# A recommender tower on one core: a contiguous copy of the dense features, a later third layer, nine one-hot slots and a new order of the gathered rows

## The chip, the cores and the metric

The kernel runs on one core of a Trainium2 chip. The metric is the time of one execution on the device, in microseconds; the number that counts is the median of timed runs. Besides, one execution is recorded by the hardware profiler, and all rows below are of that one. The core has TensorE (matrix products and transposes, writing to PSUM), VectorE, ScalarE, GpSimd (POOL in the rows) and SyncE, which run at the same time and meet at semaphores. PE is TensorE's matmuls, PEld its weight loads, DVE VectorE, ACT ScalarE, SP SyncE, PEclk the clock granted to TensorE as a part of its full 2.4 GHz.

## The reference

There are 2048 samples with 128 dense features each, and 26 tables of rows of 128 numbers (12 tables have 1000 rows, the others 1250 to 125000). For each sample

```
e = stack(table_i[ids[:, i]] for i in 26 tables)        # 2048 x 26 x 128
c = concat([dense, e])                                  # 27 features of 128
g = c @ c^T for each sample, upper triangle without diagonal: 351 pairs
h = concat([dense, 351 pairs, dense])                   # 607 inputs
y = relu(relu(h @ W1 + b1) @ W2 + b2) @ W3              # 512, 256, 1
```

All is float32. Since dense stands twice in h, the kernel adds the two parts of W1 once and uses their sum.

## The kernel before

**Tiling.** The samples are 16 tiles of 128, and four tiles are a block of 512 (blocks 0 to 3). Everything on TensorE works with samples along the free dimension, so each feature has to come as a 128 x 512 piece of `emb`, with features interleaved: a pair of samples has 59 words.

**Two ways to a table row.** Eleven of the tables of 1000 rows are held on chip as `table_hl`, each split into a high and a low part, and are looked up by one-hot products. A lookup k has 8 chunks of 128 table rows. For each chunk VectorE compares the ids (`lids`) with row numbers and makes a one-hot tile `hot` (L536, 128x512), and TensorE multiplies it by the high and the low part (L363, L364). A step `look` is half a lookup, 4 chunks, 8 matmuls. ScalarE copies the result to `emb` (L459, `look_out`). There are 11 lookups in a block, 44 in all. The other 15 tables are gathered by GpSimd (L340), one indirect DMA for 128 samples of one table, 15 for a tile and 60 for a block. SyncE adds the dense rows. The 16 features of a tile form four groups of four, the last with three tables and dense. A group takes one of 8 slots of `rows`; TensorE transposes its four parts (L374, step `embed`), and ScalarE places them in `emb` (L469).

**Gram matrices and layers.** When a block's features stand in `emb`, TensorE forms the products of all features of a sample for each tile (L393, step `gram`, 64 x 2 instructions in the trace), VectorE turns them (L546) and ScalarE picks the pairs (L480 to L487). The Gram matrix of a block's first tile needs all lookups of the block and the tile's own groups; that of the second tile needs all groups of the block. After that come the first layer's dense part (L420, chunk 3, which reads `dense_part`, a view on `emb` with a step of 59 words), the transposes of the pairs (L405, step `z`), the three other chunks of the first layer (L420), the second layer (L431) and the third (L439). TensorE does these between the first lookups of the following block. fp32 matmuls appear as two instructions each in the trace.

**Order.** Each engine executes its instructions in the written order. The order comes from one list of steps with times: `look_time`, `embed_time`, offsets from the end of a block for the layers. The list is sorted, and every engine runs its own part of it. GpSimd runs freely: for a gather it waits only for its slot, and at a block's start for the Gram matrix of the previous block's third tile (L333), since from there on the previous block no longer needs the slots in question.

**Names.** `HOTS` is the number of slots for one-hot tiles, 10. `l3` is the step of the third layer on TensorE and of the copy of y and its store on ScalarE.

Of the kernel before, what the change touches and what calls it, by code (L numbers as in the profile page):

```python
# [9 lines left out]
FEATURES = TABLES + 1  # L10
# [3 lines left out]

BLOCK_LOOKUPS = [11] * 4
# [7 lines left out]
BAND = 5  # L23
BLOCK = 512
# [22 lines left out]
def dlrm_tower(nc, dense, ids_gathered, ids_looked_up, tables, w1_dense, w1_pairs, b1, w2, b2, w3, out):  # L47
# [6 lines left out]
    BLOCKS = BATCH // BLOCK  # L54
    IN_BLOCK = BLOCK // TILE
# [5 lines left out]
    GROUP = [grouped(list(range(BLOCK_LOOKUPS[t // IN_BLOCK], FEATURES))) for t in range(TILES)]  # L61
# [6 lines left out]

    SECOND, PAIR_WIDE = 32, 59
    KCH = [128, 128, PAIRS - 256, DIM]  # L70
    N1, N2 = HIDDEN1 // 128, HIDDEN2 // 128
    HOTS = 10
# [13 lines left out]
    FIRST, LENGTH, GROUP_TIME = 98.0, 94.0, 5.0  # L86

    def begins(b):
        return 3.0 if b == 0 else 3.0 + FIRST + LENGTH * (b - 1)

    def ends(b):
        return begins(b) + (FIRST if b == 0 else LENGTH)

    def look_time(k, h):
        b, i = LOOKS[k]
        if b == 0:
            return 9.0 + 5.3 * (i + h / 2)
# [23 lines left out]
    for b in range(BLOCKS):  # L121
        first = b * IN_BLOCK
        last_rows = embed_time(first + IN_BLOCK - 1, len(GROUP[first]) - 1)
        at(last_rows - 3.0, "gram", first)
        at(last_rows + 0.4, "turn", first)
        at(last_rows + 0.5, "gram", first + 1)
        at(last_rows + 4.1, "gram", first + 2)
        at(last_rows + 4.2, "turn", first + 1)
        at(last_rows + 4.3, "pairs", first)
        at(last_rows + 7.7, "gram", first + 3)  # L130
        at(last_rows + 7.8, "turn", first + 2)
        at(last_rows + 7.9, "pairs", first + 1)
        at(last_rows + 11.3, "turn", first + 3)
        at(last_rows + 11.4, "pairs", first + 2)
        at(last_rows + 14.6, "pairs", first + 3)
        after = ends(b)
        at(after + 0.1, "l1", b, 3)
        for c in range(3):
            at(after + 5.0 + 0.1 * c, "z", b, c)
            at(after + 6.5 + 4.0 * c, "l1", b, c)  # L140
        for n in range(N1):
            at(after + 16.0 + 1.0 * n, "h1", b, n)
            at(after + 18.6 + 1.8 * n, "l2", b, n)
        at(after + 25.5, "h2", b)
        at(after + 27.0, "l3", b)
    at(58, "weights")
# [15 lines left out]
    for b in range(1, BLOCKS):  # L162

        t = b * IN_BLOCK
# [3 lines left out]
    with ctx:  # L168
# [17 lines left out]
        pairs = nc.alloc_sbuf_tensor_at("pairs", [128, IN_BLOCK, PAIRS], fp32, offset=h1_at)  # L186
# [10 lines left out]
        lids = sb("lids", [128, LIDS, BLOCK], i16)  # L197
        w1_sb = sb("w1_sb", [128, 4, HIDDEN1])
# [58 lines left out]
        def emb_bank(use):  # L257
            i = emb_bank_of[use]
            return emb_ps[:, 512 * i:512 * i + 512]

        def layer_bank(n):
            return mix_ps[:, 512 * n:512 * n + 512]
# [18 lines left out]
        dense_part = bass.AP(emb, FEATURES - 1, [[EMB_WIDE, 128], [32 * PAIR_WIDE, BLOCK // 64], [SECOND, 2], [PAIR_WIDE, 32]])  # L281

        @block.sync
        def _(sp):
# [34 lines left out]
        def _(pool):  # L319
# [8 lines left out]
            for t in range(TILES):  # L328
                if t == 1:
                    pool.wait_ge(ids_in, 16)  # L330
                if t % IN_BLOCK == 0:
# [19 lines left out]
        def _(pe):  # L351
            def look(k, h):
                use, i = ("look", k, 0), LOOKS[k][1]
                bank = emb_bank(use)
# [4 lines left out]
                for c in range(h * CHUNKS // 2, (h + 1) * CHUNKS // 2):  # L359
# [3 lines left out]
                    pe.matmul(bank[:, :], table_hl[:, i, 0, cols], hot[:, n % HOTS, :], start=(c == 0), stop=False)  # L363
# [235 lines left out]
```

## Time and profile before

| | us |
|---|---|
| median of 3 timed runs | 428.47 (428.03 to 428.75) |
| the profiled execution's own time | 426.81 |
| its span | 425.0 |
| busy: TensorE | 382.4 (90%) |
| busy: weight loads | 274.1 (64%) |
| busy: VectorE | 224.4 (53%) |
| busy: ScalarE | 145.3 (34%) |
| busy: GpSimd | 258.2 (61%) |

The span is the time from the first to the last record of the profiled execution; the 1.8 us between it and the execution's own time lie outside all records. A busy share says how long an engine had an instruction under way, not whether the end of the program waited for it. That is in the chain of waits, which follows the work that ended last back through the program. The chain's share by engine is 76% TensorE, 16% GpSimd (block 0) and 5% issue. In a timeline row the bracket at the end gives how long the engine had been idle before the instruction, and what it had waited for.

### The profile page before, as it was taken

Reading aid. Unit: us, or ns where it says so; the run is one execution under the profiler, and the core shown is the slowest. Engines: PE = TensorE matmul, PEld = TensorE weight load, DVE = VectorE, ACT = ScalarE, POOL = GpSimd, SP = SyncE. Lnnn points to the kernel's source line nnn. Section 1 sums busy time; section 2 is a strip of 40 time slices with the busy share of each in tenths; the row PEclk is TensorE's granted clock in tenths of the full one; section 3 lists DMA queues with packets and bytes.
Section 4 is the critical chain, followed back from the end, with each engine's and each line's share of the span. In section 5 each row is a group of like instructions: output and inputs, shape, how many; then the busy total and the mean of one; then the engine's idle time right before and its main releaser. Section 6 shows DMA issues by size and latency. Waiting matters only on the chain.

```text
span 425.0 us, 7915 instructions
## 1 busy us (share of the span) xinstructions
PE 382.4 (90%) x3308; PEld 274.1 (64%) x3308; DVE 224.4 (53%) x414; ACT 145.3 (34%) x320; POOL 258.2 (61%) x248
## 2 busy tenths in 40 slices
PE   6758977359999979999999979999999979999997
PEld 6646865248466648889456638889456638889442
DVE  1847995005944439807925349807925349807300
ACT  2342643212322234443223234443223234442421
POOL 6788887750777777731777777721777777720000
PEclk9886989859999999999999989999999989999999
DMA  7992232210122132320222232410232232310000
GB/s 196 388 326 73 63 78 59 68 51 10 45 70 67 49 82 63 105 52 12 57 68 61 60 76 58 106 45 17 55 70 57 59 78 60 77 28 4 2 0 0
DMA packets 19872, 30.74 MB, mean 72 GB/s; under 512 B 5657, under 2 KB 13977, under 8 KB 19836
## 3 DMA queue, kind: packets, MB, share of 16 engines
q0 software_dynamic: 7680, 15.74, 14.3%
q1 hardware_dynamic: 12148, 14.48, 12.1%
q8 instruction: 26, 0.43, 0.4%
q14 instruction: 10, 0.08, 0.1%
q10 hardware_dynamic: 8, 0.01, 0.0%
HBM read 30.21 MB, written 0.01 MB: 71 GB/s over the span
## 4 chain that ended last, share of the span: by engine, by line
PE 76%; POOL 16%; issue 5%; ACT 2%; DMA 1%; POOLq 0%
PE mix_ps L420 17%; POOL rows L340 16%; PE emb_ps L363 14%; PE emb_ps L364 14%; PE mix_ps L393 7%; PE emb_ps L393 7%; PE mix_ps L431 6%; PE emb_ps L374 6%; PE mix_ps L439 3%; PE emb_ps L405 1%; ACT h L508 1%; ACT emb L469 1%; DMA rows<-table,gather_ids 1%; DMA gather_ids<-ids_gathered 0%; ACT emb L459 0%
## 5 line engine op out<-in xcount | busy, mean ns | idle before, releaser
L340 POOL DMA_INDIRECT rows<-table,gather_ids x240 | 257.2, 1072 | 116.3 <-issue 70.4
L536 DVE TENSOR_SCALAR hot<-lids,row_number 128x512 fp32r<-128x512 int16 x352 | 160.2, 506 | 92.0 <-PE emb_ps L364 83.6
L363 PE MATMUL emb_ps<-hot,table_hl 128*128 128x512 f32 x352 | 154.5, 439 | 10.8 <-DVE hot L536 10.8
L364 PE MATMUL emb_ps<-hot,table_hl 128*128 128x512 f32 x352 | 140.8, 400 | 0.0
L363 PEld LDWEIGHTS emb_ps<-hot,table_hl 128*128 128x128 f32 x352 | 68.3, 194 | 30.6 <-issue 13.7
L364 PEld LDWEIGHTS emb_ps<-hot,table_hl 128*128 128x128 f32 x352 | 68.4, 194 | 19.1 <-issue 6.3
L469 ACT ACTIVATE emb<-emb_ps 128x512 f32<-128x512 f32 x64 | 43.2, 689 | 103.0 <-PE emb_ps L374 101.8
L459 ACT ACTIVATE emb<-emb_ps 128x512 f32<-128x512 f32 x44 | 50.2, 1140 | 81.7 <-PE emb_ps L364 81.7
L546 DVE STREAM_TRANSPOSE turned<-mix_ps 32x832 uint32<-32x832 uint32 (+1 forms) x24 | 25.2, 1049 | 58.6 <-PE mix_ps L393 58.2
L374 PE MATMUL emb_ps<-ident,rows 128*128 128x128 f32 x256 | 39.9, 284 | 16.4 <-DMA rows<-table,gather_ids 16.4
L374 PEld LDWEIGHTS emb_ps<-ident,rows 128*128 128x128 f32 x256 | 31.8, 146 | 29.8 <-DMA rows<-table,gather_ids 18.7
L420 PE MATMUL mix_ps<-z_x,w_sb 128*128 128x512 f32 (+1 forms) x96 | 43.2, 595 | 0.0
L393 PE MATMUL emb_ps<-emb 128*64 128x52 f32 x1024 | 31.5, 221 | 3.4 <-ACT emb L469 3.4
L393 PEld LDWEIGHTS emb_ps<-emb 128*64 128x64 f32 x1024 | 30.8, 138 | 4.2 <-ACT emb L469 4.2
L393 PE MATMUL mix_ps<-emb 128*64 128x52 f32 x1024 | 32.5, 224 | 0.0
L393 PEld LDWEIGHTS mix_ps<-emb 128*64 128x64 f32 x1024 | 31.7, 142 | 0.8 <-ACT emb L459 0.5
L546 DVE STREAM_TRANSPOSE turned<-emb_ps 32x832 uint32<-32x832 uint32 (+1 forms) x24 | 25.2, 1050 | 11.2 <-PE emb_ps L393 10.8
L420 PEld LDWEIGHTS mix_ps<-z_x,w_sb 128*128 128x128 f32 (+1 forms) x96 | 17.6, 190 | 18.5 <-issue 18.2
L431 PE MATMUL mix_ps<-h_x,w_sb 128*128 128x512 f32 x64 | 29.4, 592 | 0.0
L420 PE MATMUL mix_ps<-emb,w_sb 128*128 128x512 f32 x32 | 29.1, 1065 | 0.0
L480 ACT ACTIVATE pairs<-turned 128x110 f32<-128x110 f32 (+4 forms) x80 | 13.3, 242 | 43.1 <-DVE turned L546 43.1
L527 DVE TENSOR_TENSOR table_hl<-raw,table_hl 128x1024 fp32r<-128x1024 f32 x11 | 13.4, 1222 | 10.4 <-ACT table_hl L453 10.4
(27 smaller groups left out, 106.0 us busy)
## 6 DMA issues: line engine op xcount, KB each, us to landing
lids<-ids_looked_up SPq DMA_DIRECT2D x44, 128.0 KB, 3.1
raw<-table SPq DMA_DIRECT2D x11, 512.0 KB, 10.5
rows<-table,gather_ids POOLq DMA_INDIRECT x240, 2.6
rows<-dense SPq DMA_DIRECT2D x16, 64.0 KB, 1.8
w_sb<-w_pairs SPq DMA_DIRECT2D x2, 256.0 KB
w_sb<-w SPq DMA_DIRECT2D x1, 512.0 KB
w_sb<-w_dense SPq DMA_DIRECT2D x1, 256.0 KB
w_stage<-w_dense SPq DMA_DIRECT2D x1, 256.0 KB
```

The costliest lines, as they stand in the source:

```text
L340: pool.indirect_dma_start(out=rows[:, use % ROW_SLOTS, q, :], out_offset=None, in_=tables[GATHERED[g]], in_offset=bass.IndirectOffsetOnAxi ...
L363: pe.matmul(bank[:, :], table_hl[:, i, 0, cols], hot[:, n % HOTS, :], start=(c == 0), stop=False)
L364: pe.matmul(bank[:, :], table_hl[:, i, 1, cols], hot[:, n % HOTS, :], start=False, stop=(c == CHUNKS - 1)).then_inc(hot_used, 1)
L374: last = pe.transpose(emb_bank(use)[:, 128 * q:128 * q + 128], rows[:, n % ROW_SLOTS, q, :], ident[:, :])
L393: last = pe.matmul(gram_ps[t % 2][64 * g:64 * g + 64, col:col + 2 * SIDE], emb[:, at_pair + 1:at_pair + 65], bass.AP(emb, at_pair, [[EMB_W ...
L420: last = pe.matmul(layer_bank(n), w1_sb[0:KCH[c], c, 128 * n:128 * n + 128], x, start=(c == 3), stop=(c == 2))
L431: last = pe.matmul(layer_bank(m), w2_sb[:, n, 128 * m:128 * m + 128], h1_x[:, n, :], start=(n == 0), stop=(n == N1 - 1))
L459: act.activation(bass.AP(emb, i, [[EMB_WIDE, 128], [PAIR_WIDE, BLOCK // 2], [SECOND, 2]]), bank.rearrange("p (u e) -> p u e", e=2), ACT.Co ...
L469: act.activation(bass.AP(emb, at_pair + first, [[EMB_WIDE, 128], [PAIR_WIDE, 64], [SECOND, 2], [1, n]]), bank[:, 0:128 * n].rearrange("p ( ...
L527: dve.tensor_tensor(table_hl[:, i, 1, :], raw[:, i, 1, :], table_hl[:, i, 0, :].bitcast(fp32), ALU.subtract).then_inc(table_low, 1)
L536: dve.tensor_scalar(hot[:, n % HOTS, :], lids[:, k % LIDS, :], row_number[:, c:c + 1], None, ALU.is_equal).then_inc(hot_ready, 1)
L546: last = dve.transpose(turned[part, t % 2, :, :].rearrange("p r (h q) -> p r h q", h=GRAM_BANKS).bitcast(u32), grams[:, SIDE * right:SIDE ...
```

## The change

1. ScalarE makes `dense_x`, a 128 x 512 tile with the dense features in the order of the products: ahead of the placing of each tile's last group it copies the 128 columns of dense from PSUM. The first layer's chunk 3 reads `dense_x` in place of `dense_part`.
2. The step `l3` has 9 more on its time. In TensorE's order it stands behind lookup 15 (of lookups 11 to 21 in block 1) and three groups, where it stood behind lookup 14.
3. `HOTS` is 9.
4. The times of lookups and groups are worked out from the block's length, which is now put at 84.1 instead of 94. The groups of a block are spread evenly up to the end of its rows, and the lookups as well. The step `weights` (VectorE adds the two parts of W1) has time 36 in place of 58.
5. Block sizes may differ (`BLOCK_TILES`), but all four are 4 tiles as before, so slices such as `0:WIDE[b]` are the whole tile.

Where line numbers differ: before L363, L364, L374, L393, L420, L439 are after L383, L384, L394, L413, L440, L459.

The order on TensorE at the end of block 1, before. L363 and L364 are lookups, L374 groups, L393 Gram matrices.

```order
L374 MATMUL emb_ps<-ident,rows 128x128 x4
L363 MATMUL emb_ps<-hot,table_hl 128x512
L364 MATMUL emb_ps<-hot,table_hl 128x512
L363 MATMUL emb_ps<-hot,table_hl 128x512
L364 MATMUL emb_ps<-hot,table_hl 128x512
L363 MATMUL emb_ps<-hot,table_hl 128x512
L364 MATMUL emb_ps<-hot,table_hl 128x512
L363 MATMUL emb_ps<-hot,table_hl 128x512
L364 MATMUL emb_ps<-hot,table_hl 128x512
L374 MATMUL emb_ps<-ident,rows 128x128 x12
L393 MATMUL mix_ps<-emb 64x52 x64
L374 MATMUL emb_ps<-ident,rows 128x128 x4
```

And the same place after (L383 and L384 lookups, L394 groups, L413 Gram matrices):

```order
L394 MATMUL emb_ps<-ident,rows 128x128 x4
L383 MATMUL emb_ps<-hot,table_hl 128x512
L384 MATMUL emb_ps<-hot,table_hl 128x512
L383 MATMUL emb_ps<-hot,table_hl 128x512
L384 MATMUL emb_ps<-hot,table_hl 128x512
L383 MATMUL emb_ps<-hot,table_hl 128x512
L384 MATMUL emb_ps<-hot,table_hl 128x512
L383 MATMUL emb_ps<-hot,table_hl 128x512
L384 MATMUL emb_ps<-hot,table_hl 128x512
L413 MATMUL mix_ps<-emb 64x52 x64
L394 MATMUL emb_ps<-ident,rows 128x128 x4
```

The first and second group of tile 7 have moved ahead, the third stands ahead of the last half lookup, and the Gram matrix follows that half directly. A group before the same half existed before too, but it was tile 6's last.

The third layer in block 1, before (L431 is the second layer, L439 the third):

```order
L431 MATMUL mix_ps<-h_x,w_sb 128x512 x2
L363 MATMUL emb_ps<-hot,table_hl 128x512
L364 MATMUL emb_ps<-hot,table_hl 128x512
L363 MATMUL emb_ps<-hot,table_hl 128x512
L364 MATMUL emb_ps<-hot,table_hl 128x512
L363 MATMUL emb_ps<-hot,table_hl 128x512
L364 MATMUL emb_ps<-hot,table_hl 128x512
L363 MATMUL emb_ps<-hot,table_hl 128x512
L364 MATMUL emb_ps<-hot,table_hl 128x512
L439 MATMUL mix_ps<-h_51,w_sb 1x512 x2
```

After (L459 is the third layer; the second layer's last product stands 24 lookup instructions and three groups further up):

```order
L394 MATMUL emb_ps<-ident,rows 128x128 x4
L383 MATMUL emb_ps<-hot,table_hl 128x512
L384 MATMUL emb_ps<-hot,table_hl 128x512
L383 MATMUL emb_ps<-hot,table_hl 128x512
L384 MATMUL emb_ps<-hot,table_hl 128x512
L383 MATMUL emb_ps<-hot,table_hl 128x512
L384 MATMUL emb_ps<-hot,table_hl 128x512
L383 MATMUL emb_ps<-hot,table_hl 128x512
L384 MATMUL emb_ps<-hot,table_hl 128x512
L394 MATMUL emb_ps<-ident,rows 128x128 x4
L459 MATMUL mix_ps<-h_51,w_sb 1x512 x2
```

So the third layer no longer follows half a lookup after the second, but three halves later, with groups between.

```diff
-    HOTS = 10
+    HOTS = 9
...
-    FIRST, LENGTH, GROUP_TIME = 98.0, 94.0, 5.0
+    LENGTH = [2.9 + 5.5 * 4 * n + 3.7 * n for n in BLOCK_TILES[:1]]
+    for b in range(1, BLOCKS):
+        LENGTH.append(5.1 * BLOCK_TILES[b - 1] + (0.93 * BLOCK_LOOKUPS[b] + 5.7) * BLOCK_TILES[b])
+
+    L3_LATER = 9.0
...
+    def last_rows(b):
+        return ends(b) - 3.7 * BLOCK_TILES[b] + 3.5
...
-        return begins(b) + 4.8 + 5.8 * (i + h / 2)
+        return begins(b) + 4.8 + (last_rows(b) - begins(b) - 6.0) / BLOCK_LOOKUPS[b] * (i + h / 2)
...
-        g = GROUP_NO[t, e] - GROUP_NO[t // IN_BLOCK * IN_BLOCK, 0]
-        return begins(t // IN_BLOCK) + GROUP_TIME * (g + 1) + 2.9
+        b = BLOCK_OF[t]
+        groups = BLOCK_TILES[b] * len(GROUP[t])
+        g = GROUP_NO[t, e] - GROUP_NO[FIRST_TILE[b], 0]
+        return last_rows(b) - (groups - 1 - g) * (last_rows(b) - begins(b) - 7.9) / (groups - 1)
...
-        at(after + 27.0, "l3", b)
-    at(58, "weights")
+        at(after + 8.0 + 17.5 * part + L3_LATER, "l3", b)
+    at(36, "weights")
...
+        dense_x = sb("dense_x", [128, BLOCK])
...
+        def by_turn(x):
+
+            return x.rearrange("p (g e q) -> p g q e", g=2, e=2)
+
+        def by_number(x):
+            return x.rearrange("p (g q e) -> p g q e", g=2, e=2)
...
-                    x = dense_part
+                    x = dense_x[:, 0:WIDE[b]]
...
                 if e == len(GROUP[t]) - 1:
-                    wait(act, dense_used, t // IN_BLOCK)
-                at_pair = t % IN_BLOCK * 64 * PAIR_WIDE
+                    wait(act, dense_used, BLOCK_OF[t])
+                    act.activation(by_turn(dense_x[:, PLACE[t] * TILE:PLACE[t] * TILE + TILE]),
+                                   by_number(bank[:, 128 * n - 128:128 * n]), ACT.Copy)
+                at_pair = EMB_AT[BLOCK_OF[t]] + PLACE[t] * 64 * PAIR_WIDE
```

## Rows read from the trace of the kernel before

**Rows 1.** Chain of waits, end of block 0. Columns: start us, us, what.
```profile
88.49 2.49 DMA rows<-table,gather_ids
...
92.14 4.92 PE mix_ps L393 x128
```

**Rows 2.** Chain of waits, end of block 1.
```profile
183.34 0.44 PE emb_ps L374 x4
...
185.63 1.31 PE emb_ps L374 x12
186.94 3.87 PE mix_ps L393 x128
190.81 0.60 PE emb_ps L374 x4
...
192.25 3.94 PE emb_ps L393 x128
196.19 3.73 PE mix_ps L393 x128
199.92 3.73 PE emb_ps L393 x128
```

**Rows 3.** Timeline of GpSimd: start us, us, instruction, idle before it.
```profile
106.44 0.95 POOL L340 DMA_INDIRECT rows<-table,gather_ids  x1 [13.24 <-PE mix_ps L393]
...
115.50 1.28 POOL L340 DMA_INDIRECT rows<-table,gather_ids  x1 [0.31 <-issue]
...
175.69 0.99 POOL L340 DMA_INDIRECT rows<-table,gather_ids  x1 [0.30 <-issue]
...
181.09 0.94 POOL L340 DMA_INDIRECT rows<-table,gather_ids  x1 [0.30 <-issue]
...
184.85 0.95 POOL L340 DMA_INDIRECT rows<-table,gather_ids  x1 [0.31 <-issue]
200.19 0.95 POOL L340 DMA_INDIRECT rows<-table,gather_ids  x1 [14.40 <-PE mix_ps L393]
```

**Rows 4.** Chain of waits, end of block 3 and the tail.
```profile
390.65 3.73 PE emb_ps L393 x128
...
401.60 1.31 PE emb_ps L405 x12
```

**Rows 5.** Chain of waits, first layer of block 0.
```profile
109.90 7.21 PE mix_ps L420 x8
...
126.07 3.44 PE mix_ps L420 x8
```

**Rows 6.** Groups of instructions by line: busy us, mean ns, idle before.
```profile
L459 ACT ACTIVATE emb<-emb_ps 128x512 f32<-128x512 f32 x44 | 50.2, 1140 | 81.7 <-PE emb_ps L364 81.7
```

**Rows 7.** Timeline of ScalarE, last pair copies of block 3.
```profile
398.49 0.51 ACT L487 ACTIVATE pairs<-turned 128x20 f32<-128x20 f32 x4
```

**Rows 8.** Timeline of TensorE, third layer of blocks 0 and 1.
```profile
154.40 1.88 PE L439 MATMUL mix_ps<-h,w_sb 128*1 128x512 f32 x4 [2.21 <-ACT h L508]
...
248.15 3.49 PE L439 MATMUL mix_ps<-h,w_sb 128*1 128x512 f32 x4 [2.21 <-ACT h L508]
```

**Rows 9.** Busy time in three stretches; columns: length, engines, PEclk, DMA share, GB/s.
```profile
60.20:63.60 3.40, 3.40 (x11) 2.66 (x10) 3.10 (x7) 1.59 (x2) 2.73 (x3) 0.51 0.36 86
70.60:74.00 3.40, 1.72 (x11) 1.50 (x11) 0.00 (x0) 1.78 (x2) 2.49 (x4) 1.00 0.19 51
...
248.15:251.60 3.45, 3.45 (x5) 0.38 (x5) 0.00 (x0) 0.00 (x0) 2.60 (x3) 0.53 0.21 63
```

**Rows 10.** Timeline of VectorE, first one-hot tiles of block 1.
```profile
113.17 4.28 DVE L536 TENSOR_SCALAR hot<-lids,row_number 128x512 fp32r<-128x512 int16 x10
```

**Rows 11.** DMA issues by line: median us from issue to landing.
```profile
rows<-table,gather_ids POOLq DMA_INDIRECT x240, 2.6
```

**Rows 12.** Timeline of TensorE, waits for rows in block 0.
```profile
59.73 0.66 PE L374 MATMUL emb_ps<-ident,rows 128*128 128x128 f32 x4 [2.33 <-DMA rows<-table,gather_ids]
...
72.29 0.65 PE L374 MATMUL emb_ps<-ident,rows 128*128 128x128 f32 x4 [1.68 <-DMA rows<-table,gather_ids]
```

More of the change, by code:

```diff
@@ L53, in dlrm_tower @@
     TILES = BATCH // TILE
-    BLOCKS = BATCH // BLOCK
-    IN_BLOCK = BLOCK // TILE
+    BLOCKS = len(BLOCK_TILES)
+    FIRST_TILE = [sum(BLOCK_TILES[:b]) for b in range(BLOCKS + 1)]
+    BLOCK_OF = [b for b in range(BLOCKS) for _ in range(BLOCK_TILES[b])]
+    PLACE = [t - FIRST_TILE[BLOCK_OF[t]] for t in range(TILES)]
+    WIDE = [TILE * n for n in BLOCK_TILES]
+    assert len(BLOCK_OF) == TILES and all(n % 2 == 0 for n in BLOCK_TILES)
+    SECOND, PAIR_WIDE = 32, 59
+    EMB_AT = [(BLOCK - wide) // 2 * PAIR_WIDE for wide in WIDE]
     def grouped(features):
@@ L59, in grouped @@
         return [features[len(features) * e // n:len(features) * (e + 1) // n] for e in range(n)]
-    GROUP = [grouped(list(range(BLOCK_LOOKUPS[t // IN_BLOCK], FEATURES))) for t in range(TILES)]
+    GROUP = [grouped(list(range(BLOCK_LOOKUPS[BLOCK_OF[t]], FEATURES))) for t in range(TILES)]
     GROUP_USES = [(t, e) for t in range(TILES) for e in range(len(GROUP[t]))]
@@ L121, in dlrm_tower @@
     for b in range(BLOCKS):
[L122 to L135, printed above, removed]
+        rows_at, first = last_rows(b), FIRST_TILE[b]
+        for j in range(BLOCK_TILES[b]):
+            t = first + j
+            at(rows_at - 3.0 if j == 0 else rows_at + 0.5 + 3.6 * (j - 1), "gram", t)
+            at(rows_at + 0.4 if j == 0 else rows_at + 0.5 + 3.6 * j + 0.1, "turn", t)
+            at(rows_at + 0.5 + 3.6 * (j + 1) + 0.2, "pairs", t)
         after = ends(b)
@@ L138, in dlrm_tower @@
         for c in range(3):
[L139 to L140 removed]
+            at(after + 5.5 + 0.1 * c, "z", b, c)
+            at(after + 6.5 + (0.5 + 0.9 * BLOCK_TILES[b]) * c, "l1", b, c)
+        part = BLOCK_TILES[b] / 4
         for n in range(N1):
[L142 to L146 removed]
+            at(after + 7.0 + (9.0 + 1.0 * n) * part, "h1", b, n)
+            at(after + 7.6 + (11.0 + 1.8 * n) * part, "l2", b, n)
+        at(after + 8.0 + 17.5 * part, "h2", b)
+        at(after + 8.0 + 17.5 * part + L3_LATER, "l3", b)
+    at(36, "weights")
     STEPS = [step for _, _, step in sorted(timed)]
@@ L362, in look @@
                     cols = slice(DIM * c, DIM * c + DIM)
-                    pe.matmul(bank[:, :], table_hl[:, i, 0, cols], hot[:, n % HOTS, :], start=(c == 0), stop=False)
-                    pe.matmul(bank[:, :], table_hl[:, i, 1, cols], hot[:, n % HOTS, :],
+                    pe.matmul(bank, table_hl[:, i, 0, cols], hot[:, n % HOTS, 0:WIDE[b]], start=(c == 0), stop=False)
+                    pe.matmul(bank, table_hl[:, i, 1, cols], hot[:, n % HOTS, 0:WIDE[b]],
                               start=False, stop=(c == CHUNKS - 1)).then_inc(hot_used, 1)
@@ L382, in gram @@
                 wait(pe, turn_done, t - 1)
-                if t % IN_BLOCK == 0 and b > 0:
+                if PLACE[t] == 0 and b > 0:
                     pe.wait_ge(y_ready, b)
-                if t % IN_BLOCK == 1:
-                    pe.wait_ge(emb_placed, max(placed["embed", u, e] for u in range(t - 1, t + 3)
+                if PLACE[t] == 1:
+                    pe.wait_ge(emb_placed, max(placed["embed", u, e] for u in range(FIRST_TILE[b], FIRST_TILE[b + 1])
                                                for e in range(len(GROUP[u]))))
@@ L401, in z @@
                 if c == 0:
-                    pe.wait_ge(pairs_done, (b + 1) * IN_BLOCK)
+                    pe.wait_ge(pairs_done, FIRST_TILE[b + 1])
                 wait_emb_bank(pe, use)
-                for t in range(IN_BLOCK):
+                for t in range(BLOCK_TILES[b]):
                     last = pe.transpose(emb_bank(use)[0:KCH[c], TILE * t:TILE * t + TILE],
@@ L438, in l3 @@
                 for m in range(N2):
-                    last = pe.matmul(layer_bank(2)[0:1, :], w3_sb[:, m:m + 1], h2[:, m, :], start=(m == 0), stop=(m == N2 - 1))
+                    last = pe.matmul(layer_bank(2, WIDE[b])[0:1, :], w3_sb[:, m:m + 1], h2[:, m, 0:WIDE[b]], start=(m == 0), stop=(m == N2 - 1))
                 last.then_inc(l3_full, 1)
```

72 lines of the change are left out of this document (37 added, 35 removed).

## The prediction, on record before the changed kernel ran

> **What bounds the kernel now.** I read the page first: by its busy shares TensorE is nearly full and GpSimd second. A share is a mean over stages, so next comes the chain of waits. In block 0 it runs along GpSimd's gathers until the third group of tile 3 lands at 90.98, then along TensorE [rows 1]. In blocks 1 to 3 it is TensorE's: three row groups, Gram matrix, the last group, three Gram matrices, and so on [rows 2]. GpSimd's timeline shows how near the second bound is. It may begin a block's 60 gathers only when the block before has three Gram matrices done (199.92, and the first gather at 200.19, 0.27 later), and issues without a gap until 184.85, for rows that TensorE takes at 190.81 [rows 2, 3]. I call a block's first gather its origin O: 106.44 and 200.19 for blocks 1 and 2, likewise 295.53 for block 3 [rows 3]. The periods from origin to origin are 93.75, 95.34 and, counted to the third Gram matrix of the last block (390.65, so 390.92), 95.39: 284.48 us in all [rows 3, 4].
>
> **The dense copy.** The first layer's dense part reads columns 59 words apart and takes 7.21 us for 8 instructions; the same product from contiguous z_x takes 3.44 [rows 5]. The copy saves TensorE 3.77 us a block. It adds to ScalarE one copy of 128 columns ahead of each tile's last embedding copy. No such copy is in the trace. Below it lies 0.13 (four short pair copies in 0.51), above it 1.14 (a strided copy of 512 columns); a quarter of the latter is 0.29, the nearer row, and I take 0.25 [rows 6, 7]. Of the 16 copies only the one in each block's last group lies on the path, where the second Gram matrix waits for ScalarE (190.81 + 0.60 to 192.25, 0.84 now) [rows 2]: 4 x 0.25, three of them inside the periods below. ScalarE's other idle time hides the rest.
>
> **The third layer later.** Now TensorE waits 2.21 us for h2 in each of blocks 1 to 3, and in two of the three the layer then takes 3.49 and 3.53 instead of 1.88, at a granted clock of 0.53 over the first of them, the lower level of 1.2 GHz and a little of 2.4 [rows 8, 9]. The third case is like the second. Two lookups on, h2 is long there, so 2.2 to 3.9 us of TensorE's time go in each.
>
> **Nine slots, weights.** VectorE makes ten one-hot tiles in 4.28 us, so a lookup's eight in 3.42; TensorE spends 1.84 on each half (183.78 to 185.63) and 0.44 on a row group, 4.12 [rows 2, 10]. I price the tenth slot at nothing; its cover is that difference and the waiting described next. If TensorE caught up with VectorE, a lookup would take 0.43 more at most, one tile. The sum of the dense weights moves up in VectorE's order, one instruction of 0.68 us behind loads issued long before: nothing.
>
> **The order at a block's end.** TensorE executes in order. Before, the last three groups ahead of the Gram matrix stood together behind the last lookup (x12). Now the groups are spread among the lookups, and half a lookup stands between the last-but-one group and the Gram matrix. From the first lookup (109.90 + 7.21 = 117.11) to the x12 TensorE takes 185.63 - 117.11 = 68.52 us. In the new order it needs, up to the third group of tile 7, one half less (1.84), two groups more (0.88) and no wait of 2.21: 65.35. It starts at O + 7.36 (113.17 + 0.43 for a tile + 0.2, as VectorE goes from the last turn to the one-hots), so it would be there at O + 72.7 [rows 2, 5, 10]. The table rows are not: the 57th gather starts at 181.09, O + 74.65 (74.89 and 75.00 in blocks 2, 3), and they land 2.6 later, at O + 77.25 [rows 3, 11]. The group before it (53rd gather, 175.69, landed at O + 71.85) is wanted at O + 70.4: a wait of 1.45, and then one of 3.1 us.
>
> From the landing on, by the rows of block 1 [rows 2, 3, 5]: group 0.44, half lookup 1.84, look_out before the Gram matrix may start 1.31 (185.63 to 186.94, formerly hidden behind the x12), Gram 3.87, group 0.60, copies 0.25 + 0.84, two Grams 3.94 + 3.73, 0.27. Sum 17.09, so a period of 94.34, then 94.58 and 94.69: 283.61 against 284.48. That is 0.87 saved where TensorE's own time fell by 21 (3 x 3.77, 3 x 2.21, 2 x 1.6). In block 0 the end is the gathers' as well, and the new order has the same rows there: +0.25.
>
> **The tail.** Behind the last Gram matrix (390.65 + 3.73, 394.38) no lookup fills in. The transposes follow the dense part at 401.60. At 3.44 it ends at 397.8, but they wait for the last pairs, 398.49 + 0.51 + 0.14 = 399.14: 2.46 saved, not 3.77 [rows 4, 7].
>
> Sum at full clock: -0.87 + 0.25 - 2.46 = -3.1 us on the profiled 425.0.
>
> **The clock.** In this trace a wait of 1.68 us left the granted clock at 1.00 (2.4 GHz), 2.33 was followed by 3.4 us at 0.51, in which a half lookup takes twice its 1.84, and 2.21 did so in two of three cases [rows 8, 9, 12]. With waits near 4 us in block 0 it stayed down, and the first Gram matrix took 4.92 instead of 3.87 [rows 1, 2]. A wait of 3.1 us, shortly after one of 1.45, should bring such a fall in two of three blocks. It lies on the group and the half lookup: up to 1.6, less where it begins during the wait or later; I take 1.2. Two make +2.4. The Trainium skill, "TensorE: Matmul & The Clock Gate", section "Why this matters for your kernels", advises against idle gaps above about 3 us between bursts. By that rule the gap of 1.45 is free and that of 3.1 is at the edge; this case's 2.21 and 2.33 lie below it and fell all the same, so the trace is stricter. By the rule alone the first rival would be likelier.
>
> -3.1 + 2.4 = -0.7. The profiled execution was timed at 426.81 (1.81 outside its span); the median of the runs shown is 428.47, 1.66 above. I apply the difference to the median: **427.8 us**.
>
> **Rivals.**
> 1. The waits come but the clock stays up, or falls once: -3.1 to -1.9, 425.4 to 426.6. For it: one wait of 2.21 without a fall. Against it: 3.1 is longer.
> 2. The rows are in time and TensorE sets the period. Then 77.25 becomes 72.7, the periods shrink by 4.6 to 4.9 us each, together 14.1: 428.47 - 3.1 - 14.1 = 411.3. For it: gathers of 0.95 + 0.30 would bring the 57th at O + 70. Against it: they took 74.65 to 75.00 in three blocks, beside the same one-hots [rows 3].
> 3. Slower: the clock falls in every block and stays down into the first Gram matrix, which then takes 4.92 instead of 3.87, as at 92.14 [rows 1, 2]. 1.6 + 1.05 = 2.65, three times 7.9: 433.3; without the Gram part, 3 x 1.6 - 3.1 = +1.7: 430.2. It decides from about 1.3 us per block. For it: block 0, where it stayed down behind repeated waits [rows 1]. Against it: those waits were longer, with less work between.
> 4. Slower: the gathers end later, since VectorE's one-hots come sooner beside them (1.28 instead of 0.95 at 115.50, beside the run of ten) [rows 3, 10]. Each 0.5 us of delay now counts in full in all three periods, +1.5, in place of slack: 429.3.
>
> **Chances.** The forecast (one and a half to two and a half falls, own range 427.0 to 428.6) 0.36; rival 1 0.27; rival 2 0.04; rival 3 0.25; rival 4 0.08. No change is within 0.2%, 0.9 us, about what a measurement can tell here. Faster takes rivals 1 and 2 and a third of the forecast, 0.43; slower rivals 3 and 4 nearly whole, 0.32; same 0.25. Range: at the low end no fall and a copy at 0.13 with rows 0.3 sooner in each period, -4.3, 424.2; at the high end rival 3 between its two values, 431.5, cut off from 433.3, and a copy at 1.14 (+3.6) left out as the least likely bound.
>
> **What would show it.** Eight dense-layer instructions in about 3.44 us; no wait of ScalarE's h2 ahead of the third layer; the transposes of tile 7's second and third group waiting for rows by about 1.5 and 3 us, again in blocks 2 and 3; a TensorE gap of 1.3 before each first Gram matrix; GpSimd's origins still 94 to 95 us apart, with no gap among its 60 gathers; the granted clock at 0.5 for 3.4 us around the last half lookup. Origins 90 us apart would refute the term for the rows, two waits without any fall that of the clock, a dense copy over 0.5 us the one of ScalarE.

## The result, and the profile after

The changed kernel takes **431.31 us** (median of 4 runs, 430.80 to 432.91) against 428.25 us (427.85 to 428.75) for the kernel before beside it: a ratio of 1.0077, 95% interval [1.0048, 1.0107]. It is 3.1 us slower where 0.7 us faster was forecast. A ratio with its interval compares only executions in the chip's faster state, so it can differ from the quotient of the medians given, which are over all executions. The profiled execution took 430.8 us, with a span of 429.0; before it was 425.0. So 4.0 us of span have to be found.

The page, shares by engine and two groups of instructions (busy us, mean ns | idle before):

```profile
PE 371.6 (87%) x3308; PEld 274.9 (64%) x3308; DVE 226.4 (53%) x414; ACT 149.5 (35%) x336; POOL 260.9 (61%) x248
...
POOL 57%; PE 20%; issue 16%; DMA 3%; ACT 2%; DVE 0%; POOLq 0%; DVEq 0%
...
L360 POOL DMA_INDIRECT rows<-table,gather_ids x240 | 260.0, 1083 | 120.5 <-issue 71.9
...
L488 ACT ACTIVATE dense_x<-emb_ps 128x128 f32<-128x128 f32 x16 | 6.6, 411 | 35.0 <-PE emb_ps L394 35.0
```

TensorE has 10.8 us less work than before, and the kernel is slower. The second line, the shares of the chain of waits, says why: 57% of it is GpSimd's gathers. TensorE's lost work was no longer what the end waited for.

The chain, at the ends of blocks 0 and 1 and in the tail (start us, us, what), the counterpart of [rows 1, 2, 4]:

```profile
91.63 2.45 DMA rows<-table,gather_ids
...
95.23 5.83 PE mix_ps L413 x128
...
110.67 0.94 POOL rows L360
...
185.40 2.51 DMA rows<-table,gather_ids
...
192.07 1.12 ACT emb L479
193.18 0.04 issue
193.23 3.94 PE mix_ps L413 x128
197.17 0.60 PE emb_ps L394 x4
...
197.80 0.39 ACT dense_x L488
198.19 0.51 ACT emb L491
...
206.78 0.94 POOL rows L360
...
393.26 3.73 PE mix_ps L413 x128
```

With block 3's first gather at 302.73 and the last block's third Gram matrix ending at 396.99, the span splits at the origins as the prediction split it:

| stretch | before | after | difference | forecast |
|---|---|---|---|---|
| to the origin of block 1 | 106.44 | 110.67 | **+4.2** | +0.25 |
| three periods (from the first gather of a block to that of the next) | 284.48 | 96.11 + 95.95 + 94.53 = 286.59 | +2.1 | -0.87 + 2.4 = +1.5 |
| the rest (third period ends 0.27 behind the last block's third Gram matrix) | 34.08 | 31.74 | -2.3 | -2.46 |
| sum | 425.0 | 429.0 | +4.0 | -0.7 |

The two waits and the fall of the clock, on TensorE's timeline of block 1 (start us, us, instruction, idle before it, which answers to [rows 8]'s form) and then in block 3:

```profile
182.97 0.66 PE L394 MATMUL emb_ps<-ident,rows 128*128 128x128 f32 x4 [1.37 <-DMA rows<-table,gather_ids]
...
187.95 0.86 PE L394 MATMUL emb_ps<-ident,rows 128*128 128x128 f32 x4 [2.47 <-DMA rows<-table,gather_ids]
...
193.23 3.94 PE L413 MATMUL mix_ps<-emb 128*64 128x52 f32 x128 [1.20 <-ACT emb L479]
...
380.02 0.66 PE L394 MATMUL emb_ps<-ident,rows 128*128 128x128 f32 x4 [2.51 <-DMA rows<-table,gather_ids]
```

The stretches behind those waits, with TensorE's granted clock in the column before the DMA share (columns as in [rows 9]): blocks 1 and 2.

```profile
188.20:191.60 3.40, 3.40 (x12) 2.73 (x10) 0.00 (x0) 0.67 (x1) 1.58 (x2) 0.51 0.23 58
283.80:287.20 3.40, 3.22 (x10) 2.73 (x11) 0.00 (x0) 0.67 (x1) 1.88 (x2) 0.51 0.22 58
```

Block 3's wait of 2.51 us brought none. From the start of a block's 57th gather, whose rows are the ones waited for, to the end of the period it was 21.38 and 21.26 us with a fall and 19.81 without: a fall costs 1.5 us.

### The profile page after: what moved, and what is told of

It is laid out like the page before. It is cut to its first block, busy times and chain, and to the rows that moved or that the text cites. A ratio compares the mean times of both kernels' runs of the same rounds, so it can differ in the third digit from the quotient of the medians.

```text
span 429.0 us, 7931 instructions
## 1 busy us (share of the span) xinstructions
PE 371.6 (87%) x3308; PEld 274.9 (64%) x3308; DVE 226.4 (53%) x414; ACT 149.5 (35%) x336; POOL 260.9 (61%) x248
## 4 chain that ended last, share of the span: by engine, by line
POOL 57%; PE 20%; issue 16%; DMA 3%; ACT 2%; DVE 0%; POOLq 0%; DVEq 0%
POOL rows L360 57%; PE mix_ps L413 8%; PE emb_ps L413 5%; PE mix_ps L440 2%; DMA rows<-table,gather_ids 2%; PE mix_ps L451 2%; PE emb_ps L394 1%; PE emb_ps L383 1%; PE emb_ps L384 1%; ACT emb L479 1%; ACT emb L491 1%; DVE turned L569 0%; PE mix_ps L459 0%; DMA gather_ids<-ids_gathered 0%; PE emb_ps L425 0%
## 5 line engine op out<-in xcount | busy, mean ns | idle before, releaser
L360 POOL DMA_INDIRECT rows<-table,gather_ids x240 | 260.0, 1083 | 120.5 <-issue 71.9
L559 DVE TENSOR_SCALAR hot<-lids,row_number 128x512 fp32r<-128x512 int16 x352 | 162.3, 511 | 74.2 <-PE emb_ps L384 66.4
L383 PE MATMUL emb_ps<-hot,table_hl 128*128 128x512 f32 x352 | 151.3, 430 | 11.4 <-DVE hot L559 11.4
L384 PE MATMUL emb_ps<-hot,table_hl 128*128 128x512 f32 x352 | 141.2, 401 | 0.0
L383 PEld LDWEIGHTS emb_ps<-hot,table_hl 128*128 128x128 f32 x352 | 68.4, 194 | 33.8 <-issue 9.1
L384 PEld LDWEIGHTS emb_ps<-hot,table_hl 128*128 128x128 f32 x352 | 68.4, 194 | 15.4 <-issue 2.9
L479 ACT ACTIVATE emb<-emb_ps 128x512 f32<-128x512 f32 x44 | 50.3, 1142 | 79.5 <-PE emb_ps L384 79.4
L491 ACT ACTIVATE emb<-emb_ps 128x512 f32<-128x512 f32 x64 | 44.6, 696 | 88.4 <-PE emb_ps L394 88.4
L394 PE MATMUL emb_ps<-ident,rows 128*128 128x128 f32 x256 | 42.5, 292 | 31.8 <-DMA rows<-table,gather_ids 31.8
L394 PEld LDWEIGHTS emb_ps<-ident,rows 128*128 128x128 f32 x256 | 32.7, 149 | 47.0 <-DMA rows<-table,gather_ids 36.8
L440 PE MATMUL mix_ps<-z_x,w_sb 128*128 128x512 f32 (+1 forms) x96 | 43.2, 595 | 0.0
L413 PE MATMUL mix_ps<-emb 128*64 128x52 f32 x1024 | 33.5, 228 | 3.6 <-ACT emb L479 3.6
L413 PEld LDWEIGHTS mix_ps<-emb 128*64 128x64 f32 x1024 | 32.6, 145 | 5.3 <-ACT emb L479 5.0
L413 PE MATMUL emb_ps<-emb 128*64 128x52 f32 x1024 | 31.5, 221 | 4.3 <-ACT emb L491 4.3
L413 PEld LDWEIGHTS emb_ps<-emb 128*64 128x64 f32 x1024 | 30.8, 138 | 5.1 <-ACT emb L491 5.1
L440 PEld LDWEIGHTS mix_ps<-z_x,w_sb 128*128 128x128 f32 (+1 forms) x96 | 17.6, 190 | 18.6 <-issue 18.2
L488 ACT ACTIVATE dense_x<-emb_ps 128x128 f32<-128x128 f32 x16 | 6.6, 411 | 35.0 <-PE emb_ps L394 35.0
L451 PEld LDWEIGHTS mix_ps<-h_x,w_sb 128*128 128x128 f32 x64 | 11.9, 189 | 10.3 <-issue 9.6
```

The lines of the kernel that those rows point to most:

```text
L360: pool.indirect_dma_start(out=rows[:, use % ROW_SLOTS, q, :], out_offset=None, in_=tables[GATHERED[g]], in_offset=bass.IndirectOffsetOnAxi ...
L383: pe.matmul(bank, table_hl[:, i, 0, cols], hot[:, n % HOTS, 0:WIDE[b]], start=(c == 0), stop=False)
L384: pe.matmul(bank, table_hl[:, i, 1, cols], hot[:, n % HOTS, 0:WIDE[b]], start=False, stop=(c == CHUNKS - 1)).then_inc(hot_used, 1)
L394: last = pe.transpose(emb_bank(use)[:, 128 * q:128 * q + 128], rows[:, n % ROW_SLOTS, q, :], ident[:, :])
L413: last = pe.matmul(gram_ps[t % 2][64 * g:64 * g + 64, col:col + 2 * SIDE], emb[:, at_pair + 1:at_pair + 65], bass.AP(emb, at_pair, [[EMB_W ...
L440: last = pe.matmul(layer_bank(n, WIDE[b]), w1_sb[0:KCH[c], c, 128 * n:128 * n + 128], x, start=(c == 3), stop=(c == 2))
```

## The experiments

Two theories stood against each other for the 4.2 us of block 0. **S**: in the new order VectorE works in block 0 without a pause, and GpSimd's gathers beside it get longer. **N**: block 0 differs from run to run by a few us, and the difference is no effect of the order. For the periods: the rows set them, and the half lookup behind the last awaited rows gives back what the shorter work saves. In "O + x", O is again the start of a block's first gather. "Last gather" is the start of block 0's 60th gather, counted from its first, and "origin" is the start of block 1's first gather, counted from the start of the span.

**The old order with the new parts**: the kernel before with nine slots, the dense copy and the third layer two half lookups later, behind lookup 15 as in the changed kernel.

```diff
-    HOTS = 10
+    HOTS = 9
-        at(after + 27.0, "l3", b)
+        at(after + 33.0, "l3", b)
-                    x = dense_part
+                    x = dense_x[:, :]
```

> The order of before, with the dense copy, nine slots and the third layer two lookups later (at 33.0 in that plan, behind lookup 15). Theory O (the loss of the changed kernel is its order: in block 0 VectorE's denser run holds up the gathers by 3 to 4 us, in blocks 1 to 3 half a lookup and the 1.3 us behind it stand behind the last rows but one): block 0's origin back near 106.5, tail 2.4 shorter, and in each period the Gram matrix follows the third group at once: O + 77.25, then 0.44, 3.87 to 4.92, 0.60, 1.2, 7.67, 0.27, so 91.3 to 92.4; in all 9 to 12 us under before, about 416 to 419. Rival C (the dense copy on ScalarE and the ninth slot cost the time, the order little): 427 to 431.

424.56 us, ratio 0.990 [0.9851, 0.9949]; span 420.0, periods 91.78, 94.83, 93.5. Faster, and by less than expected. In blocks 2 and 3 TensorE arrives early at the last groups, waits, and the clock falls on the Gram matrix instead of on a half lookup. Its timeline, end of block 2:

```profile
277.93 1.12 PE L374 MATMUL emb_ps<-ident,rows 128*128 128x128 f32 x4 [2.88 <-DMA rows<-table,gather_ids]
278.98 6.17 PE L393 MATMUL mix_ps<-emb 128*64 128x52 f32 x128
```

6.17 instead of 3.87 us [rows 2]. So this kernel has the parts that gain without the order that loses, but too much lead.

**The dense copy, and the third layer, each without the other** (the first also with nine slots):

> Before with the dense copy and nine slots alone. Theory O: TensorE's 3.77 us come off each period as far as the rows allow: 91.2 (block 1), 91.8 and 91.8 instead of 93.75, 95.34, 95.39, tail 2.2 to 2.5 shorter: 9 to 12 us under before, ratio about 0.975. Rival C (the copy on ScalarE and the lost slot cost what TensorE saves): within 2 us of before.

417.87 us, ratio **0.9778 [0.9742, 0.9813]**; span 412.9, periods 91.89, 91.7, 91.09. As expected. TensorE arrives at the awaited group with 0.58 us to spare, the clock does not fall behind it, and the Gram matrix takes 3.94 us:

```profile
184.25 0.66 PE L374 MATMUL emb_ps<-ident,rows 128*128 128x128 f32 x4 [0.58 <-DMA rows<-table,gather_ids]
184.84 3.94 PE L393 MATMUL mix_ps<-emb 128*64 128x52 f32 x128
```

> Before with the third layer behind lookup 15 alone (33.0 instead of 27.0), ten slots. Theory O: the waits of 2.21 and the slow third layers go; periods of 91.3 to 91.8 instead of 93.75 to 95.4, tail as before: 6 to 10 us under before, ratio 0.977 to 0.986. Rival (the time given free is lost again before the last groups, by a wait for rows and a fall of the clock): periods of 93 to 95, within 4 us of before.

421.48 us, ratio 0.9844 [0.9801, 0.9887]; span 420.1, first two periods 92.87 and 92.36. Each part alone gains. The two together (0.990) gain less than the dense copy alone; against the third layer alone the intervals overlap, so that they gain less than this too is not shown.

**The last half lookup ahead of the awaited rows**: the changed kernel, with blocks 1 to 3 taking it before the third group of tile 7.

```diff
+        if b > 0 and g == groups - 2:
+            return last_rows(b) - 3.5
```

> The changed kernel with one exchange in each of blocks 1 to 3: the last half lookup stands ahead of the last-but-one group, so the Gram matrix follows that group. Theory O: 1.84 and most of 1.2 to 1.3 come off behind the landing, and a fall of the clock lies on the Gram matrix (at most +1.05) and no more on the half lookup: periods of 91.5 to 92.7 instead of 94.5 to 96.1, block 0 still late: 420 to 423. Rival C: 430 to 431, since ScalarE and the slots are as before the exchange.

426.36 us, ratio 0.988 [0.9822, 0.9938]; span 424.0, periods 91.39, 92.60, 94.73, though its block 0 was slow (last gather at O + 95.97, origin 113.52). Against the changed kernel's 96.11, 95.95 and 94.53 the first two periods show that the half lookup's place, with the fall of the clock that it carries, costs 3 to 5 us each. The third is no shorter, but its rows came 2.0 us later (57th gather at O + 76.76 against O + 74.72, behind one gather of 3.26 us); from its 57th gather on it took 17.98 us where the changed kernel took 19.81.

**Idle products in the wait**: the changed kernel, with TensorE doing 11 products into a bank nobody reads ahead of the third group of tiles 7, 11 and 15.

```diff
+                if t > 3 and PLACE[t] == 3 and e == 2:
+                    for _ in range(11):
+                        pe.matmul(mix_ps[:, 1536:1664], ident[:, :], ident[:, :], start=True, stop=True)
```

> The changed kernel with 11 idle products of 128x128 (about 2 us of TensorE at its full clock, their result is thrown away) ahead of the wait for the third group of tiles 7, 11 and 15; they fit into the 2.5 us of that wait. If the falls of the clock come from these waits: no fall between the last lookups and the Gram matrices, periods of 94.3 to 94.7 (283.6 in all instead of 286.6), 2 to 3 us under the changed kernel. If the falls have another cause, or the loss is only the wait itself: periods as in the changed kernel or longer, up to +0.5 each.

429.10 us (12 runs), ratio 1.0023 [1.0002, 1.0044]. Its timeline and the stretch around it:

```profile
187.22 2.62 PE L391 MATMUL mix_ps<-ident 128*128 128x128 f32 x22
189.85 0.66 PE L397 MATMUL emb_ps<-ident,rows 128*128 128x128 f32 x4
```

```profile
184.00:194.00 10.00, 7.92 (x61) 6.70 (x62) 0.00 (x0) 3.08 (x4) 6.16 (x7) 1.00 0.27 65
```

No fall in any of the three blocks. That alone could be chance: in the four profiles of this order without the products (the changed kernel twice and two kernels below) 6 of 12 block ends lost time to a fall. The timed runs bear it out: the interval lies below the changed kernel's [1.0048, 1.0107], and the difference of the ratios is 2.3 us. The periods less the start of their 57th gather are 19.80, 20.12 and 19.77, where a fall made 21.3. So it is the idle time that brings the falls. Without them the periods are 94.49, 94.84 and 96.0 (the third has its 57th gather 1.5 us later), close to the 94.34 to 94.69 of the prediction.

**Block 0 back in the old order**, first its groups, then the sum of the weights too:

```diff
+        if b == 0:
+            return begins(0) + 5.0 * (g + 1) + 2.9 + (last_rows(0) - begins(0) - 82.9) * (g > 11)
-    at(36, "weights")
+    at(58, "weights")
```

> The changed kernel with only block 0's groups placed as in before. Theory O: the 60 gathers of block 0 take 89 to 90 us instead of 92.8, the first origin falls from 110.7 to about 107, all else the same: 3 to 4 us under the changed kernel, 427.5 to 428.5. Rival C: no difference to the changed kernel, 431.

433.84 us (10 runs), ratio 1.0064 [1.0022, 1.0107], not the gain of 3 to 4 us. Its profiled execution took 438.05 us, 4.2 above the median (span 436.2, last gather at O + 95.35), and the kernel before scattered from 427.70 to 434.17 beside it. By itself this speaks for theory N. Since the one profile is of a long execution, it settles little; the next kernel has the weights' old place too.

> The changed kernel with the whole of block 0 as before: the groups' places and the addition of the dense weights at 58. Theory O2 (block 0 is late by where the addition of the weights or the groups stand): third Gram matrix at 106 to 108, 2.5 to 4 us under the changed kernel on the same chip. Theory S (VectorE's run of short instructions holds the gathers up by amounts that a small shift alters, so any order scatters): no steady difference to the changed kernel, the end of block 0 anywhere from 106 to 113.

429.09 us (12 runs), ratio 1.0050 [1.0017, 1.0083]; last gather at O + 88.36, origin 105.67, a little sooner than in the kernel before. Its profiled execution (425.77) was the fastest of the twelve and 1.0 us under the kernel before's, while its timed runs are 0.5% above it. What they lose beyond the changed order's periods and tail is not explained.

> The changed kernel once more, on another chip of the kind, beside the kernels that follow. Block 0's third Gram matrix was done at 110.4 in its first profile and at 106.2 in that of before. If block 0 is late by the order of the groups or of the weights: 109 or later again and a ratio of about 1.007 to before. If block 0's end is only scattered from run to run: anything between 106 and 113, and the ratio follows it.

The changed kernel itself on that chip: 430.83 us, ratio 1.0106 [1.0058, 1.0155], span 426.6, last gather at O + 91.31, origin 108.34. Its periods again exceed those of before: 286.58 in all, against 286.59 in the first profile. That the sums agree is chance. Here only block 3 has a fall; in blocks 1 and 2 the 57th gather came at O + 75.57 and O + 75.46, 0.8 us later than in the first profile, and waits of 2.55 and 2.52 us brought no fall, while one of 2.46 did:

```profile
186.50 0.66 PE L394 MATMUL emb_ps<-ident,rows 128*128 128x128 f32 x4 [2.55 <-DMA rows<-table,gather_ids]
...
376.18 1.12 PE L394 MATMUL emb_ps<-ident,rows 128*128 128x128 f32 x4 [2.46 <-DMA rows<-table,gather_ids]
```

By the medians the old block 0 is worth 1.7 us, and the two intervals overlap.

**The new order in block 0 alone**: the kernel before, with only the groups of block 0 where the changed kernel has them.

```diff
+        if t < IN_BLOCK and g < 15:
+            return min(10.9 + 5.77 * g, 47.0 + 2.2 * g)
```

> Before with only block 0's groups on TensorE and ScalarE in the order of the changed kernel; ten slots, no dense copy, the addition of the dense weights where it was. Theory O: block 0's gathers take 92 to 93 us instead of 89.5 and its first Gram matrix is later by as much: 3 to 4 us over before, 431.5 to 432.5. If instead the earlier addition of the weights or the dense copy made block 0 late: no difference, 428.3.

432.23 us, ratio 1.0073 [1.0041, 1.0105]. The periods are 93.74, 95.36 and 95.38, those of before, and the whole loss stands in block 0: last gather at O + 94.93, origin 112.44. Its GpSimd timeline:

```profile
51.36 4.79 POOL L342 DMA_INDIRECT rows<-table,gather_ids  x1 [0.30 <-issue]
56.45 4.00 POOL L342 DMA_INDIRECT rows<-table,gather_ids  x1 [0.30 <-issue]
```

Two gathers of the same size as all others, at four to five times the usual 0.95 us.

**VectorE held back**: the kernel before, in block 0 with VectorE at most three one-hot tiles ahead of TensorE instead of ten.

```diff
-                    wait(dve, hot_used, n - HOTS + 1)
+                    wait(dve, hot_used, n - (HOTS if n >= CHUNKS * LOOKUPS else 3) + 1)
```

> Before, and in block 0 VectorE may be only 3 one-hot tiles ahead of TensorE instead of 10, so that its instructions stand apart. Theory S: the gathers of block 0 that took 2 to 4 us shrink to 1.0 to 1.6, the 60 gathers take 80 to 86 us instead of 89.5 to 95, the first origin comes at 98 to 104, and the time falls by 3 to 8 us with less scatter. Rival (the long gathers come from their DMAs beside the table loads and not from VectorE): the 60 gathers stay at 89 to 95 and the time is that of before or, by slower lookups, up to 2 us more.

420.23 us, ratio **0.9842 [0.9795, 0.9889]**; last gather at O + 83.88, origin 101.94. As theory S expected, the gathers end sooner when VectorE is held back. The rival of its expectation, DMAs beside the table loads, finds no support: the DMA share below hardly moves (0.30 and 0.31). Of the 6.2 us of span gained, 4.5 lie in block 0 and 1.6 in block 2's period, which has no fall here. The same stretch of block 0 in three kernels (length, then PE, PEld, DVE, ACT and POOL busy with counts, clock, DMA share, GB/s). Before:

```profile
39.00:64.00 25.00, 22.67 (x101) 18.31 (x101) 23.40 (x48) 14.73 (x17) 21.04 (x14) 0.92 0.30 74
```

After:

```profile
39.00:64.00 25.00, 25.00 (x120) 19.77 (x119) 25.00 (x53) 15.34 (x19) 21.64 (x12) 1.00 0.26 64
```

With VectorE held back:

```profile
39.00:64.00 25.00, 22.40 (x101) 16.27 (x101) 23.78 (x46) 13.86 (x16) 19.85 (x17) 1.00 0.31 75
```

The seventh column is what counts: 14, 12 and 17 gathers in 25 us, while VectorE did 48, 53 and 46 instructions. VectorE's busy share is not the measure, for held back it was busy 23.78 us against 23.40 before; it is never more than three one-hots ahead of TensorE, and eight of them take 3.95 us (at 46.80) instead of 3.25. What a single one looks like, first GpSimd's and then VectorE's timeline of the changed kernel:

```profile
37.51 2.07 POOL L360 DMA_INDIRECT rows<-table,gather_ids  x1 [0.30 <-issue]
39.88 4.00 POOL L360 DMA_INDIRECT rows<-table,gather_ids  x1 [0.30 <-issue]
44.19 2.42 POOL L360 DMA_INDIRECT rows<-table,gather_ids  x1 [0.30 <-issue]
```

```profile
39.38 1.21 DVE L549 TENSOR_TENSOR table_hl<-raw,table_hl 128x1024 fp32r<-128x1024 f32 x1
40.52 3.25 DVE L559 TENSOR_SCALAR hot<-lids,row_number 128x512 fp32r<-128x512 int16 x8
43.69 1.21 DVE L549 TENSOR_TENSOR table_hl<-raw,table_hl 128x1024 fp32r<-128x1024 f32 x1
```

A gather that starts at 39.88 ends at 43.88, when the run of eight one-hots has ended and the next `TENSOR_TENSOR` is under way. This instruction is the split of a table into high and low part; VectorE makes eleven of them, all in block 0, and none in blocks 1 to 3. In the kernel before VectorE has gaps here (0.93 us ahead of 40.14), and no gather between 38.8 and 45.7 takes over 1.95 us. The gaps come from ScalarE: its high parts of the tables stand behind the copies of earlier groups, and VectorE waits for them.

A run of one-hots without a pause is not enough by itself. In block 1 of the changed kernel three gathers lie within thirteen one-hots, VectorE's timeline and GpSimd's:

```profile
117.39 5.45 DVE L559 TENSOR_SCALAR hot<-lids,row_number 128x512 fp32r<-128x512 int16 x13
```

```profile
119.70 1.28 POOL L360 DMA_INDIRECT rows<-table,gather_ids  x1 [0.30 <-issue]
121.29 1.28 POOL L360 DMA_INDIRECT rows<-table,gather_ids  x1 [0.31 <-issue]
```

Over all fourteen profiles, of 1520 gathers of blocks 1 to 3 that had only one-hots beside them in their first 0.94 us, 15 took over 1.3 us (at most 3.26). In block 0 it was 30 of 213 (at most 3.66), and of the 223 whose first 0.94 us met a table split or the sum of the weights it was 134, up to 4.79. So the long gathers go with one-hots packed around the splits. That is read from traces: no run moved or removed the splits, and which of the two is needed stays open.

**Two versions made from this.** The first is the old order with all new parts and the first Gram matrix ahead of a half lookup instead of behind it; the second adds the wait that holds VectorE back.

```diff
-        at(last_rows - 3.0, "gram", first)
+        at(last_rows - 5.5, "gram", first)
```

> The order of before with dense copy, nine slots, later third layer (as the first of the experiments), and besides each block's first Gram matrix ahead of the last two groups. The rows' landing at O + 77.25 is then covered by the Gram matrix (from about O + 75), the last group waits for its landing at O + 81.0, then 0.6, 1.1, 7.67 and 0.27: periods of 90.6 without a long idle time of TensorE, so without a fall of its clock, against 91.8 to 94.8 in the version without this. Block 0 ends about 1.6 sooner. 415 to 418 on a chip where before takes 428 to 430. If instead the falls of the clock are not tied to the waits for rows, the periods stay above 92.5.

418.22 us, ratio 0.9794 [0.9746, 0.9841]; periods 93.91, 90.01, 92.16. Falls still came, in the second Gram matrix of two blocks (6.59 and 5.49 us, behind waits of 1.73 and 1.07 for the last group and 1.07 more ahead of each). The expected 90.6 was met in one.

> The order of before with dense copy, nine slots, third layer later, each block's first Gram matrix ahead of the last two groups, and in block 0 VectorE at most 3 one-hot tiles ahead of TensorE. If the gains add: block 0 as in the spaced run (third Gram matrix at 100 to 102, a little sooner by the Gram matrix's place), periods of 90 to 93.9, tail 32.0: 407 to 412 on a chip where before takes 427 to 430. If VectorE's spacing costs the lookups that then decide: no gain over 418.

**409.00 us** (403.97 to 412.10), ratio **0.9481 [0.9432, 0.9529]** (0.955 by the medians of all runs); span 404.2, last gather at O + 82.2, origin 98.82, periods 90.15, 91.25 and 92.25. It beats both kernels. Its page and its timeline at the end of block 2:

```profile
PE 370.2 (92%) x3308; PEld 274.1 (68%) x3308; DVE 230.7 (57%) x414; ACT 147.9 (37%) x336; POOL 249.6 (62%) x248
```

```profile
264.25 3.94 PE L393 MATMUL mix_ps<-emb 128*64 128x52 f32 x128 [0.32 <-ACT emb L459]
...
270.55 0.66 PE L374 MATMUL emb_ps<-ident,rows 128*128 128x128 f32 x4 [1.78 <-DMA rows<-table,gather_ids]
...
272.28 3.94 PE L393 MATMUL emb_ps<-emb 128*64 128x52 f32 x128 [1.07 <-ACT emb L472]
```

TensorE's work is that of the changed kernel to within 1.4 us. The 25 us between their spans are waits and low clock, and GpSimd's busy time, shorter by 11.3 us for the same 240 gathers.

## Why the prediction was wrong

**The step that failed** is one sentence: "In block 0 the end is the gathers' as well, and the new order has the same rows there: +0.25." It measured +4.2. The rows are the same, the time of their gathers is not: the 57th gather, whose rows are waited for, starts at 91.63 instead of 88.49, which is 3.1 of the 4.2. Another 0.9 is the first Gram matrix, 5.83 instead of 4.92 [rows 1]. TensorE waits 3.8 us for the rows ahead of it in both kernels; but in the new order its waits begin sooner (3.60 us ahead of 70.67, where before the long ones begin with 4.07 ahead of 81.12), and its granted clock is at 0.50 until about 99.5 instead of 94.4:

```profile
87.00:99.00 12.00, 6.00 (x80) 5.27 (x82) 0.00 (x0) 1.34 (x2) 7.19 (x8) 0.50 0.19 51
```

The last 0.2 is the dense copy, the only term that the forecast had. The duration of a gather was taken as a constant of GpSimd. In block 0 it depends on what VectorE does beside it, and the new order took VectorE's pauses away. Rival 4 named this mechanism, but looked for it in the periods, where it did not appear in this profile (57th gather at O + 74.73 and O + 74.69 in blocks 1 and 2, against 74.65 before) and was worth 0.8 us in two blocks of the second one, and priced it from one gather of 1.28 us. That block 0 is where VectorE is busiest (94% of 39 to 64), and that single gathers of block 0 took 2 to 3.2 us, stood in the trace of the kernel before and was not asked.

How sure is it? Over the profiles the last gather of block 0 starts at O + 88.36 to O + 90.93 in the six with the old order (mean 89.8), at O + 91.31 to O + 95.97 in the five with the new groups (mean 93.9), at O + 82.2 and O + 83.9 with VectorE held back. The one that doesn't fit is the long profile of the first restored block 0, O + 95.35. Without it the effect of the order is +4.1 by these means, with it among the old ones +3.3, beside a scatter of 2 us and more, so N has a part. That VectorE's lead is a lever rests on the kernel that changed only this, and which ended its gathers 4.5 us before any of the old order. In timed runs the order is shown from one side: the new groups in block 0 alone cost 0.73% [0.41, 1.05], but taking them out of the changed kernel gained no more than 1.7 us, with overlapping intervals.

**The waits and the end of a block.** The third group's rows land at 187.91, O + 77.24, where 77.25 was forecast. The waits are 1.37 and 2.47 us (forecast 1.45 and 3.1, the second 0.6 too long) and that ahead of the first Gram matrix 1.20 (1.31). The argument that TensorE's 21 us would be swallowed held: with the falls removed the first two periods are 94.49 and 94.84, with the half lookup moved ahead 91.39 and 92.60, and in the old order with the dense copy 91.89 and 91.7. "Two lookups on" for the third layer was two half lookups; its wait for h2 went all the same.

**The clock.** Two of three blocks fell, as forecast, at 1.5 us each instead of 1.2: with +2.1 for +1.5 the periods are the smaller part of the miss. That it was just two is partly luck, for the second profile of the same kernel had one. The idle times do not tell alone which: 2.47, 2.43 and 2.46 fell, 2.51, 2.52 and 2.55 did not. The Trainium skill, "TensorE: Matmul & The Clock Gate", section "Why this matters for your kernels", advises against idle gaps above about 3 us; here gaps of 2.4 us, 2.5 us behind one of 1.4, were enough at half of the block ends, and with the gap filled none came. The measurement decides: that advice is too lax for this kernel.

**The dense copy.** 0.39 us alone, and the copy behind it is shorter (0.39 + 0.51 against 0.68 for the one copy before), so 0.22 on the path where 0.25 was taken. The first layer's dense part reads contiguous data, and the third layer waits no more in blocks 0 to 2:

```profile
L440 PE MATMUL mix_ps<-dense_x,w_sb 128*128 128x512 f32 x32 | 14.8, 605 | 0.0
...
L459 PE MATMUL mix_ps<-h,w_sb 128*1 128x512 f32 x16 | 7.5, 591 | 0.8 <-ACT h L530 0.8
```

605 ns against 1065 for the strided one (in sequence 0.43 against 0.90). The only wait left of the third layer is the tail's.

**The tail.** -2.3 for -2.46: as forecast, the transposes wait for the last pairs (405.39, 1.03 us).

**Two sums of the prediction** are a little off: rival 2's periods shrink by 14.2 together and not 14.1, and the low end of the range, with 4 x 0.12 and 3 x 0.3 off -3.1, comes to -4.5 and not -4.3. Neither bears on the result.

**Nine slots.** No cost showed in the kernel that had them with the dense copy; they were not run alone.

## What to carry to other kernels

Shortening the busiest engine pays only where it is what ends last: here a copy that costs 0.2 us on the path made the kernel, with nine slots and in the old order, 2.2% faster, and the same copy in an order that puts half a lookup between the last awaited rows and the Gram matrix came out with the rest at 0.8% slower. When a change makes an engine wait less, look at what else uses the gaps it had: in block 0 GpSimd's gathers took longer as soon as VectorE's pauses were gone. And keep the lead short: a wait above 2 us ahead of a critical matmul can cost another 1.5 us or more through the clock.

## What the runs showed of the hardware

- **VectorE can hold up GpSimd's indirect DMAs.** One issue takes 0.94 to 0.99 us where VectorE pauses (at most 1.12, in block 0), at most 1.28 beside nearly all runs of one-hots, and up to 4.79 in block 0, where one-hots stand around table splits without a gap. Meanwhile no further gather is issued. The Trainium skill, "SBUF — State Buffer", section "Who interferes with whom", has a port pair that VectorE and GpSimd lock in turn, the loser fully blocked while VectorE is in a two-port mode. The trace agrees in part: gathers get longer beside VectorE, but most of those beside one-hots by 0.33 us at most; whether these instructions are in that mode no run here shows. In this case one issue can last through some ten VectorE instructions in a row, and a wait put into VectorE's program, nothing else, made the kernel 1.6% faster.
- **A fall of the clock can be filled away.** 2.62 us of products that nobody reads, in place of idle time, kept the granted clock at 1.00 at the ends of all three blocks, where without them 6 of 12 ends lost 1.3 to 1.6 us to a fall.
- **Two gains can be less than one.** The dense copy (with nine slots) gains 2.2%, the later third layer alone 1.6%, both 1.0% (measured on another chip, beside other runs of the kernel before; only the difference to the dense copy is clear of the intervals). In block 2 of the kernel with both TensorE waits 2.88 us ahead of the Gram matrix, which then takes 6.17 us. The kernels with one of them have no fall behind block 0; that this is the reason for the whole difference is not shown.
